# One tile of 64 fetched row by row from two queues in a graph message-passing kernel

## The diff under test

Tile 61 of each block from the second on is no longer gathered by GpSimd. Its 128 rows are fetched a block ahead by 128 single-row DMAs, 64 issued by SyncE (eight after each edge load) and 64 by ScalarE (two after each seed), with row numbers that each engine loads into registers from a small index buffer. VectorE splits one product per block in two, and the loops of SyncE, ScalarE and VectorE hold two blocks in place of one. `hand` takes the place of `far_sel`, which moves into `x_ring`. `src_hand` holds the row numbers of tile 61, one block to a line.

```diff
+        far_sel = x_ring[:, 3, 0:2, :].rearrange("p t d -> p (t d)")
+        hand = sb("hand", [P, 2, D])
+        hand_idx = x_ring[0:1, 2, 2, :].bitcast(I32).rearrange("a (z p) -> a z p", z=2)
...
-            edge_block(0, 1)
-            edge_block(1)
-            with sp.Fori(2, NBLK) as b:
-                edge_block(b)
+            def load_hand_indices(b, z):
+                sp.dma_start(hand_idx[:, z, :], src_hand[bass.ds(b, 1), :]).then_inc(hand_idx_loaded[z], 16)
+
+            def fetch_rows(z, first, rows=8):
+                for p in range(first, first + rows, 8):
+                    _, at = nc.values_load_multi_w_load_instructions(
+                        hand_idx[0:1, z, p:p + 8], engines=[nc.sync.engine], min_val=0, max_val=N - 1,
+                        skip_runtime_bounds_check_because="src holds row numbers of x")
+                    for k in range(8):
+                        sp.dma_start(hand[p + k:p + k + 1, z, :], node_table[bass.ds(at[k], 1), :]
+                                     ).then_inc(hand_landed[z], 16)
+
+            def edge_block(b, z, turns):
+                static = isinstance(b, int)
+                if not (static and b < 2):
+                    sp.wait_ge(msg_ready, 32 * b - 1)
+                sp.wait_ge(hand_idx_loaded[1 - z], 16 * turns)
+                if not (static and b in (0, NBLK - 1)):
+                    sp.wait_ge(act_indices_read, b)
+                    load_hand_indices(b + 2, z)
+                for c in range(4):
+                    for s in range(2):
+                        if not (static and b == 0 and c == 0):
+                            load_edges(4 * b + c, s)
+                        if (c, s) == (0, 1) and not (static and b < 2):
+                            sp.wait_ge(out_ready, b - 1)
+                            sp.dma_start(x_res, rows_of(x, 2 * b - 4, 2)).then_inc(x_res_loaded, 16)
+                        if not (static and b == NBLK - 1):
+                            fetch_rows(1 - z, 16 * c + 8 * s)
+            load_hand_indices(1, 1)
+            load_hand_indices(2, 0)
+            for z in range(4):
+                sp.wait_ge(node_stored[z], 16 * stores_in(z))
+            edge_block(0, 0, 1)
+            edge_block(1, 1, 1)
+            with sp.Fori(1, NBLK // 2) as p:
+                edge_block(2 * p, 0, p + 1)
+                edge_block(2 * p + 1, 1, p + 1)
+            edge_block(NBLK - 1, 0, NBLK // 2 + 1)
...
-                    gather(b, c, 1, 6 if c == 3 else 8)
+                    gather(b, c, 1, 8 if c < 3 else 6 if isinstance(b, int) and b == 0 else 5)
...
-            def seed_block(b):
+            def load_indices(z, p):
+                return nc.values_load_multi_w_load_instructions(
+                    hand_idx[0:1, z, p:p + 8], engines=[nc.scalar.engine], min_val=0, max_val=N - 1,
+                    skip_runtime_bounds_check_because="src holds row numbers of x")[1]
+
+            def seed_block(b, z, turns):
                 done = not (isinstance(b, int) and b < 2)
+                fetch = not (isinstance(b, int) and b == NBLK - 1)
+                act.wait_ge(hand_idx_loaded[1 - z], 16 * turns)
+                if done:
+                    act.wait_ge(msg_ready, 32 * b - 1)
                 for c in range(4):
                     for j in range(8):
                         seed(4 * b + c, j)
+                        if fetch:
+                            p = 64 + 16 * c + 2 * j
+                            if j % 4 == 0:
+                                at = load_indices(1 - z, p)
+                            for k in range(2):
+                                row = act.dma_start(hand[p + k:p + k + 1, 1 - z, :],
+                                                    node_table[bass.ds(at[2 * (j % 4) + k], 1), :])
+                                row.then_inc(act_landed[1 - z], 16)
+                            if (c, j) == (3, 7):
+                                act.sem_inc(act_indices_read, 1)
...
-            with act.Fori(2, NBLK) as b:
-                seed_block(b)
+            with act.Fori(1, NBLK // 2) as p:
+                seed_block(2 * p, 0, p + 1)
+                seed_block(2 * p + 1, 1, p + 1)
+            seed_block(NBLK - 1, 0, NBLK // 2 + 1)
...
-                nc.vector.tensor_tensor(msg[:, q, :, :], ps_E[q][:], rows, ALU.mult).then_inc(msg_ready, 1)
+                if (c, u, r) == (3, 3, 0) and hand_turn:
+                    z, turns = hand_turn
+                    nc.vector.tensor_tensor(msg[:, q, 0, :], ps_E[q][:, 0, :], gathered[:, s, 2 * q, :], ALU.mult)
+                    dve.wait_ge(hand_landed[z], 8 * P * turns)
+                    dve.wait_ge(act_landed[z], 8 * P * turns)
+                    nc.vector.tensor_tensor(msg[:, q, 1, :], ps_E[q][:, 1, :], hand[:, z, :], ALU.mult).then_inc(msg_ready, 1)
+                else:
+                    nc.vector.tensor_tensor(msg[:, q, :, :], ps_E[q][:], rows, ALU.mult).then_inc(msg_ready, 1)
...
-            edge_block(1)
-            edge_block(2)
-            with dve.Fori(3, NBLK) as b:
-                edge_block(b)
+            edge_block(1, (1, 1))
+            edge_block(2, (0, 1))
+            with dve.Fori(0, (NBLK - 3) // 2) as p:
+                edge_block(2 * p + 3, (1, p + 2))
+                edge_block(2 * p + 4, (0, p + 2))
```

More of the change, by code:

```diff
@@ L5, with gnn_program @@
 QUAD = 4 * TE
-def gnn_program(nc, x, src, src_raw, dst, base, edge, w_node, b_node, w_edge, b_edge, w_out, b_out, out):
+def gnn_program(nc, x, src, src_raw, src_hand, dst, base, edge, w_node, b_node, w_edge, b_edge, w_out, b_out, out):
     import concourse.bass as bass
@@ L73, in gnn_program @@
         sel = sb("sel", [P, 2, 4, WIN])
-        far_sel = sb("far_sel", [P, BW])
+        far_sel = x_ring[:, 3, 0:2, :].rearrange("p t d -> p (t d)")
+        hand = sb("hand", [P, 2, D])
+        hand_idx = x_ring[0:1, 2, 2, :].bitcast(I32).rearrange("a (z p) -> a z p", z=2)
         src_all = sb("src_all", [P, 64 * (NBLK + 1)], I32)
@@ L181, in gnn_program @@
         raw_landed = sem("raw_landed")
+        hand_idx_loaded = [sem(f"hand_idx_loaded{z}") for z in range(2)]
+        act_indices_read = sem("act_indices_read")
+        act_landed = [sem(f"act_landed{z}") for z in range(2)]
+        hand_landed = [sem(f"hand_landed{z}") for z in range(2)]
         raw_stats = sem("raw_stats")
@@ L270, in load_edges @@
                              edge[bass.ds(g, 1), :, :].rearrange("a k e -> k a e")).then_inc(e_loaded[s], 16)
[L272 to L278, removed]
@@ L458, in _ @@
             nc.scalar.copy(dst_f[:, NCUT:], dst_i[:, NCUT:]).then_inc(idx_cast, 1)
-            seed_block(0)
-            seed_block(1)
-            with act.Fori(2, NBLK) as b:
-                seed_block(b)
+            for z in range(4):
+                act.wait_ge(node_stored[z], 16 * stores_in(z))
+            seed_block(0, 0, 1)
+            seed_block(1, 1, 1)
+            with act.Fori(1, NBLK // 2) as p:
+                seed_block(2 * p, 0, p + 1)
+                seed_block(2 * p + 1, 1, p + 1)
+            seed_block(NBLK - 1, 0, NBLK // 2 + 1)
             act.wait_ge(flag_ready, 1)
@@ L591, in landed, with multiply @@
                 if (s, h) == (1, 1):
-                    return 224 * b + (224 if c == 3 else 64 * c + 64)
+                    if isinstance(b, int) and b == 0:
+                        return 224 if c == 3 else 64 * c + 64
+                    return 208 * b + (224 if c == 3 else 64 * c + 80)
                 return 64 * (4 * b + c + 1)
-            def multiply(b, c, u, r):
+            def multiply(b, c, u, r, hand_turn):
                 i = 4 * b + c
@@ L659, in finish_block, with edge_block @@
                 add_x(out_ready)
-            def edge_block(b, turns=4, last_quad=3):
+            def edge_block(b, hand_turn=None, turns=4, last_quad=3):
                 done = not (isinstance(b, int) and b < 2)
@@ L667, in edge_block @@
                         for r in range(2):
-                            multiply(b, c, u, r)
+                            multiply(b, c, u, r, hand_turn)
                             if r == 0 and not (isinstance(i, int) and i == 0 and u == 0):
@@ L710, in _ @@
             redo = dve.value_load(redo_flag[0:1, 0:1], min_val=0, max_val=N)
-            edge_block(NBLK, 1)
+            edge_block(NBLK, turns=1)
             flush(IT - 1, 2)
@@ L739, in far_tile @@
                         k = tau * NB + b
-                        nc.vector.tensor_scalar(far_sel[:], iota_w[:], s_f[:, 5:6], None, ALU.is_equal).then_inc(g_sel, 1)
+                        nc.vector.tensor_scalar(far_sel, iota_w[:], s_f[:, 5:6], None, ALU.is_equal).then_inc(g_sel, 1)
                         dve.wait_ge(g_sel, 2 * k + 1)
@@ L919, in _ @@
                         ).then_inc(last_mm, 1)
-_INS = ["x", "src", "src_raw", "dst", "base", "edge", "w_node", "b_node", "w_edge", "b_edge", "w_out", "b_out"]
```

(5 more changed lines are left out.)

## What the kernel has to compute

```python
h = jnp.maximum(_layernorm(x, axis=-1), 0.0)          # x: 6250 nodes x 256, f32
node_t = h @ W_node + b_node
edge_t = edge_attr_128 @ W_edge + b_edge              # 206250 edges x 128 -> 256
messages = node_t[src] * edge_t
aggregated = jax.ops.segment_sum(messages, dst, num_segments=6250)   # dst is sorted
out = x + aggregated @ W_out + b_out
```

## The kernel as it stood

| | |
|---|---|
| median of 3 runs | 2053.44 us (2052.55 to 2056.73) |
| profiled execution, own time | 2053.22 us |
| span in its profile | 2051.4 us |
| TensorE busy | 1734.8 us (85%) |
| GpSimd busy | 1535.4 us (75%) |
| VectorE busy | 948.1 us (46%) |
| ScalarE busy | 583.5 us (28%) |

### Its profile

How to read it: one execution, slowest core, us unless ns; L and a number is a source line. 1 busy time by engine, 2 the same in 40 slices (tenths; PEclk the granted TensorE clock), 3 DMA queues, 4 the chain that set the end, 5 groups by cost and what they waited for, 6 DMA issues and landing times.

```text
span 2051.4 us, 35845 instructions
## 1 busy us (share of the span) xinstructions
PE 1734.8 (85%) x10471; PEld 1535.5 (75%) x10471; DVE 948.1 (46%) x2107; ACT 583.5 (28%) x1027; POOL 1535.4 (75%) x1622
## 2 busy tenths in 40 slices
PE   8879889888898887898888898798788898788887
PEld 6668778777787777787777787787677787677776
DVE  6455444444444444444444444444444454444443
ACT  6522222222222222222222222232222222222221
POOL 7677777777777777777777777777777777777774
PEclk9989999999999899999999999999999999999998
DMA  8745555555555555545555555555555555545553
GB/s 299 254 141 168 170 157 167 167 166 167 166 164 169 167 159 174 165 157 177 156 167 175 160 166 167 165 167 167 165 166 167 167 163 171 166 156 177 163 160 114
DMA packets 127777, 347.53 MB, mean 169 GB/s; under 512 B 30770, under 2 KB 45340, under 8 KB 127644
## 3 DMA queue, kind: packets, MB, share of 16 engines
q0 software_dynamic: 77376, 211.39, 35.0%
q1 hardware_dynamic: 44012, 128.92, 18.1%
q10 hardware_dynamic: 6256, 6.03, 0.9%
HBM read 333.39 MB, written 12.82 MB: 169 GB/s over the span
## 4 chain that ended last, share of the span: by engine, by line
POOL 25%; issue 23%; DMA 20%; PE 19%; DVE 9%; DVEq 5%; POOLq 0%; ACT 0%; SPq 0%; ACTq 0%
POOL gathered L329 25%; DMA gathered<-node_table,src_stage 19%; PE ps_A L830 10%; PE ps_E L816 7%; DVE msg L608 6%; DVEq L612 3%; DMA x_ring<-in_x 1%; PE ps_E L790 1%; DVE aggT L617 1%; DVEq L617 0%; DVEq L607 0%; DVE stat L488 0%; PE ps_E L780 0%; PE ps_B L857 0%; PE ps_B L839 0%
## 5 line engine op out<-in xcount | busy, mean ns | idle before, releaser
L329 POOL DMA_INDIRECT gathered<-node_table,src_stage x1562 | 1484.5, 950 | 481.5 <-issue 416.1
L830 PEld LDWEIGHTS ps_A<-sel,msg 128*128 128x128 f32 x6448 | 877.0, 202 | 422.4 <-issue 246.9
L830 PE MATMUL ps_A<-sel,msg 128*128 128x80 f32 x6448 | 886.6, 283 | 299.3 <-DVE msg L608 298.4
L816 PE MATMUL ps_E<-we_sb,e_sb 128*128 128x256 f32 x3224 | 899.8, 404 | 0.0
L401 ACT COPY ps_E<-bias 128x512 f32<-128x512 f32 x802 | 472.9, 590 | 1417.3 <-DVE msg L608 1414.8
L608 DVE TENSOR_TENSOR msg<-ps_E,gathered 128x512 f32<-128x512 f32 x781 | 536.2, 687 | 622.1 <-DMA gathered<-node_table,src_stage 579.8
L816 PEld LDWEIGHTS ps_E<-we_sb,e_sb 128*128 128x128 f32 x3224 | 582.3, 200 | 51.4 <-issue 0.5
L585 DVE TENSOR_TENSOR sel<-ps_I,rel 128x320 f32<-128x320 f32 x403 | 194.3, 482 | 132.5 <-issue 128.9
L617 DVE TENSOR_TENSOR aggT<-aggT,ps_A 128x160 f32 x403 | 129.7, 322 | 271.0 <-PE ps_A L830 193.7
L857 PE MATMUL ps_B<-wn_sb,hT_sb 128*128 128x256 f32 x200 | 63.6, 475 | 0.0
L316 POOL DMA_INDIRECT raw<-in_x,src_early x50 | 47.4, 948 | 15.1 <-issue 15.1
(11 more groups left out here) (67 smaller groups left out, 248.5 us busy)
## 6 DMA issues: line engine op xcount, KB each, us to landing
e_sb<-in_edge SPq DMA_DIRECT2D x202, 512.0 KB, 3.9
gathered<-node_table,src_stage POOLq DMA_INDIRECT x1562
x_ring<-in_x SPq DMA_DIRECT2D x12, 512.0 KB, 6.3
node_table<-msg SPq DMA_DIRECT2D x24, 256.0 KB, 4.9
x_ring<-in_x SPq DMA_DIRECT2D x23, 256.0 KB, 5.5
out<-out_sb ACTq DMA_DIRECT2D x23, 256.0 KB, 4.6
raw<-in_x,src_early POOLq DMA_INDIRECT x50
src_all<-in_src SPq DMA_DIRECT2D x1, 704.0 KB, 6.2
```

The costliest lines, as they stand in the source:

```text
L329: pool.indirect_dma_start(out=gathered[:, s, j, :], out_offset=None, in_=node_table, in_offset=bass.IndirectOffsetOnAxis(ap=src_stage[:, c ...
L816: last = nc.tensor.matmul(ps_E[j % 4][0:TE, t, :], e_sb[:, (j // 4) % 2, c * TE:(c + 1) * TE], we_sb[:], start=False, stop=True, skip_grou ...
L830: last = nc.tensor.matmul(ps_A[u % 2][:, h, 0:WIN], msg[0:TE, j % 4, t, h * P:(h + 1) * P], sel[0:TE, u % 2, 2 * r + t, :], start=(r == 0 ...
```

## Expected

The prediction took GpSimd's gathers, one every 1.25 us, to bound the kernel. Removing one in each of 24 blocks, 24 x 1.25 = 30 us, led to 2024 us, in a range of 2021 to 2052 us.

## On the chip

The kernel needs nearly the same time, 0.28% less.

The changed kernel took 2050.04 us (median of 14 runs, 2044.09 to 2052.43) against 2055.15 us (14 runs, 2052.55 to 2061.58). The ratio is 0.9972, with a 95% interval of 0.9963 to 0.9981: faster, but by about 5 us where 30 us were forecast. The profiled execution took 2047.5 us with a span of 2045.7 us (before: 2053.22 us, span 2051.4 us).

The account below looks back on a forecast made before the run.

Parts of the forecast that it names:

- GpSimd sets the pace at 1.25 us a gather: On GpSimd: it starts a gather every 1.25 us, 0.945 us of work and about 0.30 us between two.
- sum of 30 us: On GpSimd's gathers: one fewer in each of 24 blocks, 24 x 1.25 = 30 us saved if GpSimd still paces.
- the price of a row: On ScalarE and SyncE: at most 0.38 us issue plus 0.30 us index load, 44 us a block for 64 rows.
- The way to a slower kernel that was named: On ScalarE: 0.9 us a row makes 79 us a block and a 2089 us kernel; slower overall had chance 0.18.
- the price of the late edge load: At block start: the edge load behind ScalarE's last index read costs one or two microseconds of the slack.
- timed its arrival: On TensorE at block start: last old product ends at 1011.97, edges arrive near 1018.5 after seed, two issues and landing.
- slack of some 6 us: At block start: some 6 us of room to absorb the late edge load; VectorE had idled 6.34 us there.
- VectorE's own restart at 1018.40 us: At block start: VectorE resumed only at 1018.40 before the change, set against edges arriving near 1018.5.

## Looking back

### Why the prediction was wrong

**The main cause.** The change made GpSimd's stream 24 gathers shorter, 30 us, and gave most of it back in 23.5 us of new waits of GpSimd, 0.7 to 2.3 us in each of 17 blocks. They come from SyncE's order: the first edge load of each block was put behind a wait for ScalarE's last index read, which itself comes after the last product of the block before. TensorE, which runs its edge products two pairs ahead, reached this load's data 6.2 to 8.4 us early in 23 blocks (172.5 us of waits in all, with one of 3.4 us), and the last two sums of the old block stood behind those edge products in its stream. VectorE could not flush the old block without the sums, the second product of the new block stood behind the flush, and that product frees the slot for GpSimd's 17th gather. Put ahead of the waits, the load no longer did this: the kernel took 2025.47 us where the original took 2050.8 us on the same chip (a ratio of 0.9880, where the changed kernel has 0.9972), with all 128 row fetches of a block in place.

**What held.** GpSimd sets the pace at 1.25 us a gather, and a gather removed is worth that much once nothing else holds GpSimd up: the three kernels that took its new waits away (the edge load ahead of the waits, only the index wait behind the load, the old sums ahead of the new edge products) took 2024.83 to 2025.47 us, 25 to 26 us less than the original on their chip. The prediction's sum of 30 us is a few microseconds too high even so. The mean gather took 950.4 ns before (1484.5 us in 1562) and 952.5 ns in the kernel with the load ahead of the waits (1465.0 us in 1538), 3.3 us over all of them.

**What held: the price of a row.** It was put at no more than 0.68 us on either queue, for issue and index load. On SyncE eight issues took 3.15 us with 0.94 us of index loads ahead of them, 0.51 us a row; on ScalarE two issues took 0.62 us, 0.14 us after the start of their seed; once in four seeds, with the index loads of the next eight rows, they took 0.86 us and started 0.88 us after it. That is 4 x 0.62 + 0.24 + 0.74 = 3.5 us for eight rows, 0.43 us a row. The way to a slower kernel that was named, 0.9 us a row on ScalarE, did not come about.

**The step that failed.** It is the price of the late edge load: one or two microseconds were put down for it, and it was 4.3 us. The prediction saw the load and timed its arrival fairly: 6.5 us behind the last product of the old block (1011.97 to 1018.5; the terms that it names add up to 5.85 us with a seed of 0.59 us, and the rest is not named), where the trace after has 6.2 us (1010.73 to 1016.92). Its slack of some 6 us was close too: 5.2 us lay between the end of the block's second product and the 17th gather that waits for it. But it held the arrival against VectorE's own restart at 1018.40 us, that is, against the first product. That one was indeed on time (1019.03 against 1018.81 us). The product that GpSimd waits for is the second, and between the two lies the flush, which needs sums that TensorE could not run past the edge products it was stuck at. The flush moved from 1019.77 to 1024.11 us and the second product from 1021.13 to 1025.46 us. GpSimd itself was 2.3 us ahead of the old trace at this point: its 17th gather was due at 1025.57 us, not at 1027.85. The prediction put nothing down for that, though a block now has a gather of 1.25 us less; how much of the 2.3 us this is was not measured. Together that is 6.6 us of a slack of 5.2 us: hence a gather 1.4 us late. The proof that the path runs through the old sums is the kernel in which the load stayed late and TensorE only ran the last two sums of a block ahead of the next block's edge products. TensorE still waited for the edges 24 times, 120 us in all, and the kernel took 2024.83 us with no wait of GpSimd over its usual 0.3 us. That the changed kernel was still a little faster is what the waits left of the 30 us.

**Strict order on TensorE.** The Trainium skill says in "TensorE: Matmul & The Clock Gate", section "The mechanism", that matmuls start and end in program order, without reordering. The trace agrees: the sums of the old block, whose last messages were ready at 1010.73 us, ran only after the edge products that had waited until 1016.92 us.

**The clock.** In the block shown TensorE ran at a granted clock of 0.50 (1.2 GHz) for some 6 us after its wait, with sums of 1.83 us in place of 1.01, and that lengthened the way to the flush. The Trainium skill, in "TensorE: Matmul & The Clock Gate", section "Loop structure matters more than you think", names a long wait for DMA between matmuls as what lets the clock drop; these rows agree. The lower clock was worth more than the waits of GpSimd themselves: from the late edges to the flush it took 7.2 us there, and 3.8 us at the full clock, 3.4 us less, while the gather was 1.4 us late. The other blocks bear this out. In the six blocks with a late load in which GpSimd did not wait, the clock rose sooner (0.67 to 0.72 on average over the first 6 us) and the flush came 5.6 to 5.8 us behind the edges; in 16 of the 17 in which it waited, the clock was 0.50 to 0.64 there and the flush came 6.1 to 7.2 us behind them (the first late block waited with 0.69 and 5.7 us). So, as an estimate from these rows, the late load would have cost nearly nothing at the full clock; no run held the clock up, so this is not shown. The lower clock alone cost nothing: with the old sums ahead, the edge products after the wait ran at it too (three pairs in 5.04 us, granted clock 0.56), and GpSimd did not wait.

**How sure the path is.** Delaying the same load further, behind eight of SyncE's row fetches and with no work added, made the kernel 2124.81 us, 80 us more than the changed kernel by the ratios, with GpSimd's waits up by 77 us. 85 to 95 us were expected for a load issued 4.1 us later; its data came only 3.4 us later, and 23 blocks of that are 78 us. And of the waits ahead of the load, moving the one on ScalarE's index reads behind it, with the index load, was enough (2025.05 us).

### What to carry to other kernels

When new waits are put into a DMA queue's program, ask what stands behind them in that queue, and for each load that comes late, what stands behind its first use in the consumer's stream: it is not only the consumer of that load that is held up, but all older work queued after it. Slack is then measured at the instruction that frees the pacing engine's buffer, not at the first one to restart. Here moving a few lines, the prefetch ahead of the waits or the old sums ahead of the new products, was worth about 19 us by the ratios, most of what the change was good for.

### What was not expected of the hardware

A fetch of one 1 KB row from either queue cost little: 0.23 us for the issue and about 0.4 us from one to the next, and 128 of them a block in place of one gather left the DMA share at 0.55 (0.53 before) and the gathers at their 1.25 us. And TensorE could stand still for 120 us at block starts, and work on at a mean granted clock of 0.50 to 0.71 in the first 5 us behind 23 of these 24 waits, without moving the kernel's time, as long as nothing old was queued behind the wait.
